# Turning attention probabilities with a scaled diagonal instead of scaling them and turning them by the unit matrix

## The chip, the core and the metric

The kernel runs on one NeuronCore of a Trainium2 chip, as one launch. The metric is the device time of one execution in microseconds (us). Five engines work side by side, each with its own instruction list: TensorE (PE, with its weight loads listed as PEld), VectorE (DVE), ScalarE (ACT), GpSimd (POOL) and SyncE (SP, which only starts DMAs here). They are tied together by semaphores alone.

## What is computed

Two layers work on 2048 rows of 512 numbers (8 batch elements of 256 tokens). In the first, each element writes its new keys and values into a paged cache, and 8 heads attend over a window of 256 positions; then comes an output projection, then a layer in which each token chooses 2 of 8 experts, whose weights are a common matrix plus sparse cells. The second layer is a low-rank adapter followed by another top-2 expert layer with two matrices per expert. The part that matters here, shortened from the reference:

```python
scores = jnp.einsum('bghtd,bgsd->bghts', qg, k_all) * SCALE
scores = jnp.where(allowed[:, None, None, :, :], scores, -jnp.inf)
p = jax.nn.softmax(scores, axis=-1)
o = jnp.einsum('bghts,bgsd->bghtd', p, v_all)
```

All of it is in float32.

## The kernel before

Attention is done in eight periods, one per batch element (B = 0 to 7). A period has 16 units, u = 0 to 15: two tiles of 128 queries times 8 heads. A tile of 128 queries can see at most 384 key positions, so a unit is a score matrix of 128 queries (partitions) by 384 keys. What happens to a unit, in order:

- TensorE multiplies queries by keys into PSUM (`dots`, L814; f32, 64 rows deep).
- VectorE adds the mask, scales, and takes the row extremum (`tops`, L1690, into `msk_s` and `nmx`).
- ScalarE takes the exponential and the sum of each row (`expo`, L1179, into `prob` and `sums`).
- VectorE takes the reciprocal of the sums of two units at once (L1698) and multiplies each row of `prob` by it, one operation per unit (L1701). Both lines are in `scale(B, j)`, which handles the pair of units 2j and 2j+1 and counts the semaphore `s_sc` up by one per unit.
- TensorE turns the 128 x 384 probabilities, three blocks of 128 x 128, into PSUM (`turn_p`, L821): the probabilities are the stationary operand, the unit matrix `ident` the moving one. `turn_pair` does two units.
- ScalarE copies the turned blocks to SBUF (`evac`, L1185, into `prob_t`), and TensorE multiplies them with the values (`mix`, L833).

`prob` has four buffers, used in turn; `expo` of unit u waits until unit u-4 has been turned. Between these steps the engines do the work of neighbouring stages, in an order written out by hand in each engine's `period` function: TensorE projects the next element's queries (`project_q`), turns queries and keys (`turn_q`, `turn_k`), and projects the finished outputs of the element before (`project`, all through `chunks` at L759); VectorE applies the rotary embedding (`rope_q`, L1578 to L1604), builds masks, chooses experts (`choose`, `place0`), and in periods 5 to 7 adds the sparse cells to the common matrix (`add_cells`, L338). TensorE's projections at PSUM bank 0 wait until `rope_q` or a copy has emptied it (semaphore `bc`).

GpSimd has one list for the whole attention: for each element it gathers old keys and values (L627, after `mix` m=3 of the element two before has been counted in `s_pv`), new ones (L636, L651), works out the query scales (L605 to L644), sends routed rows (L657), and between these scatters 32 pieces of sparse cells with addition (L665), each of which waits for the one before it. When all have landed, SyncE loads the sums (`fetch_m`) and VectorE adds them.

`zrow` is an SBUF tile of 128 x 516 zeros. GpSimd clears it at the start (L576). SyncE writes it out behind the last row of each expert's list (`zero_ends`, L341 to L346), in layer one and again in layer two, after the counts of rows are known (semaphore `r_end`, set in `ends`, L1798). Nothing else uses it.

After the attention TensorE goes on into the expert tiles of layer one; VectorE does the rest of the routing between the first of them (`last_routing`, L2013).

Of the kernel before, what the change touches and what calls it, by code (L numbers as in the profile page):

```python
# [10 lines left out]
ALU = mybir.AluOpType  # L11
# [3 lines left out]
P = 128  # L15
NB, T, D = 8, 256, 512
# [3 lines left out]
NH, NG, HD = 8, 4, 64  # L20
# [35 lines left out]
def words(region, off, dims, dt=F32, parts=P):  # L56

    n = int(np.prod(dims))
    a = region[0:parts, off:off + n]
    if dt != F32:  # L60
        a = a.bitcast(dt)
    if len(dims) == 1:
        return a
    names = "abcd"[:len(dims)]
    return a.rearrange(f"p ({' '.join(names)}) -> p {' '.join(names)}",
                       **{c: int(d) for c, d in zip(names[1:], dims[1:])})


def program(nc, d):
    ctx = ExitStack()  # L70
    with ctx:
        def sb(name, shape, dt=F32):
            return ctx.enter_context(nc.sbuf_tensor(name, shape, dt))
# [57 lines left out]
        prob = [words(R2, 5888 + KW * s, [KW]) for s in range(4)]  # L131
# [31 lines left out]
        lora_a = words(R3, 5384 + KC * DG, [KC, P])  # L163
        lora_b = sb("lora_b", [P, DG])
        zrow = sb("zrow", [P, DX])
        end_i = sb("end_i", [P, NE], I32)
        x2_rows = words(R4, 0, [NT, DX])


        ident = sb("ident", [P, P])  # L170
# [55 lines left out]
        rsum = sb("rsum", [P, NH])  # L226
# [46 lines left out]
        ps = ctx.enter_context(nc.psum_tensor("ps", [P, 8, 512], F32))  # L273
# [12 lines left out]
        S = {}  # L286
# [13 lines left out]
        def wait(eng, semaphore, value):  # L300

            if not isinstance(value, int) or value > 0:
                eng.wait_ge(semaphore, value)
# [259 lines left out]
        def _(po):  # L563
# [9 lines left out]
                             pattern=[[-1, P]], channel_multiplier=1)  # L573
            po.drain().then_inc(S["consts"], 1)
            po.memset(zero, 0.0)
            po.memset(zrow[:], 0.0)  # L576
            po.drain().then_inc(S["zero_ok"], 1)
            po.memset(tri[:], 1.0)
            po.memset(ones[:], 1.0)
# [176 lines left out]
        def _(pe):  # L756
# [60 lines left out]
            def turn_p(B, u):  # L817
                wait(pe, S["s_sc"], 16 * B + u + 1)
                wait(pe, S["s_pe"], 16 * B + u - 1)
                for c in range(3):  # L820
                    m = pe.transpose(ps[:, 6 + u % 2, c * P:(c + 1) * P], prob[u % 4][:, c * P:(c + 1) * P], ident[:])  # L821
                m.then_inc(S["s_pt"], 1)

            def mix(B, m, s):
# [52 lines left out]
            def turn_pair(B, j):  # L877
                turn_p(B, 2 * j)
                turn_p(B, 2 * j + 1)
# [512 lines left out]
        def _(ve):  # L1392
            TT, TS, CP = ve.tensor_tensor, ve.tensor_scalar, ve.tensor_copy
# [300 lines left out]
            def scale(B, j):  # L1694

                v = 2 * j
                wait(ve, S["s_exp"], 16 * B + v + 2)
                ve.reciprocal(rsum[:, v % NH:v % NH + 2], sums[:, v:v + 2])  # L1698
                ve.drain()
                for u in (v, v + 1):  # L1700
                    TS(prob[u % 4], prob[u % 4], rsum[:, u % NH:u % NH + 1], None, ALU.mult).then_inc(S["s_sc"], 1)  # L1701

            def row_high(at, x, t, half):
                wait(ve, bk, at[x] + 1)
# [88 lines left out]
            def place0(at, t, b=0):  # L1793
                wait(ve, bk, at["rt"] + 1)
                ve.memset(junk[:, 3:4], 0.0)
                return place(a_rows, t, 0, ps[:, b, 0:2 * NE], ps[:, b, 2 * NE:4 * NE], (bc, 1))

            def ends():  # L1798
                ve.drain()
                CP(end_i[:], run[:])  # L1800
                ve.drain().then_inc(S["r_end"], 1)
# [119 lines left out]
            def period(B, s, mid, first, last):  # L1921
# [10 lines left out]
                if not last:  # L1932
                    outside(B + 1)
                scale(B, 0)
                tops(B, 5)
                scale(B, 1)
                tops(B, 6, 7)
                between(B, 2)
                if not last:
                    rope_q(2 * B + 2, (0,))  # L1940
                    build_mask(0)
                tops(B, 8)
                scale(B, 2)
                if not last:
                    rope_q(2 * B + 2, (1,))
# [67 lines left out]
            def last_routing():  # L2013

                for _ in place0(at, NT - 2, 6):
                    pass
                ends()
                yield
                for ready in tiles(0):
                    if ready in (True, None):  # L2020
                        yield
# [21 lines left out]
            def layer0(h, odd, slots, after, between=()):  # L2043
# [20 lines left out]
                ve.drain()  # L2064
            meta0(0, 0, BOTH)
            listed = last_routing()
            for i in range(EARLY // 2 + 2):
                layer0(i // 2, i % 2, BOTH, BOTH, listed)
# [167 lines left out]
```

## Time and profile before

| | |
|---|---|
| Median of 3 runs | 998.61 us (997.00 to 1004.59) |
| The profiled execution | 1000.8 us |
| Its span | 999.0 us |
| Mean granted TensorE clock | 0.965 |
| PE busy | 941.4 us, 4720 instructions |
| PE weight loads busy | 617.5 us, 4721 |
| DVE busy | 563.4 us, 2456 |
| ACT busy | 400.1 us, 1256 |
| POOL busy | 361.8 us, 475 |

The span runs from the first to the last recorded instruction of the profiled execution. Busy time of PE counts each matmul to its modelled end, and matmuls overlap, so starts tell more than durations. A granted clock of 1.00 is 2.4 GHz, 0.50 is 1.2 GHz; a value between is a mean over a stretch. The first `tops` of the eight periods stand at 96.8, 145.1, 181.6, 224.1, 261.4, 299.6, 343.6 and 389.6 us; the last turn of probabilities starts at 426.4 us.

### The profile page before, as it was taken

To read this page: it belongs to the slowest core of one execution; us is meant where nothing else is said; L and a number is where in the kernel's file an instruction comes from. 1 tells how busy PE (TensorE), PEld (TensorE's weight loads), DVE (VectorE), ACT (ScalarE), POOL (GpSimd) and SP (SyncE) were. 2 spreads that over 40 slices of the span, in tenths; PEclk is the share of its full clock that TensorE was granted. 3 is DMA by queue.
4 is the path that set the end of the run, shared out by engine and by line. 5 is a ranking of instruction groups with operands and counts; after the bars stand their busy time and mean duration, and the time that the engine had idled before them with its cause. 6 is when DMAs were issued, how large, how long until landed. Compare 5 with 4: busy or idle time off the path is not lost.

```text
span 999.0 us, 18622 instructions
## 1 busy us (share of the span) xinstructions
PE 941.4 (94%) x4720; PEld 617.5 (62%) x4721; DVE 563.4 (56%) x2456; ACT 400.1 (40%) x1256; POOL 361.8 (36%) x475
## 2 busy tenths in 40 slices
PE   8999999979987887899999999999999999999997
PEld 3448566646654545554444447888767767767774
DVE  5777859868767989955333433556733333333332
ACT  3643457646665554521111112223524334334332
POOL 3566014567774334043333340333321211211212
PEclk9995699999999999899999999999999999999999
DMA  7863932354438237059988737994844544544431
GB/s 262 263 255 111 357 107 65 87 151 108 122 77 298 73 105 252 22 161 216 228 212 195 193 77 251 356 380 149 245 91 110 119 89 107 122 91 104 105 73 34
DMA packets 82068, 160.39 MB, mean 161 GB/s; under 512 B 17479, under 2 KB 22743, under 8 KB 80464
## 3 DMA queue, kind: packets, MB, share of 16 engines
q1 hardware_dynamic: 45712, 95.39, 29.0%
q0 software_dynamic: 24832, 42.71, 20.8%
q10 hardware_dynamic: 11456, 21.51, 6.7%
q8 instruction: 25, 0.41, 0.2%
q14 instruction: 43, 0.35, 0.1%
HBM read 102.17 MB, written 69.00 MB: 171 GB/s over the span
## 4 chain that ended last, share of the span: by engine, by line
PE 52%; DMA 20%; DVE 10%; issue 7%; POOL 5%; DVEq 3%; SPq 1%; ACT 0%; POOLq 0%; ACTq 0%
PE ps L759 44%; DMA acc<-R,tok_i 9%; DMA m_buf<-tot,cell_i 8%; PE ps L765 3%; DVE R L338 2%; POOL m_buf L665 2%; DMA R<-acc 1%; DVE R L1701 1%; PE ps L833 1%; DMA R<-rows 1%; DMA R<-in_x_t 1%; DMA R<-m_buf 1%; POOL R L627 1%; PE ps L814 1%; DVEq L2064 1%
## 5 line engine op out<-in xcount | busy, mean ns | idle before, releaser
L759 PE MATMUL ps<-R 128*128 128x128 f32 (+4 forms) x2768 | 678.9, 401 | 20.9 <-DVE R L1581 11.8
L759 PEld LDWEIGHTS ps<-R 128*128 128x128 f32 x2768 | 416.8, 193 | 231.8 <-issue 213.9
L729 POOL DMA_INDIRECT out_x<-R,tok_i x39 | 60.6, 1554 | 225.8 <-DVEq L2158 146.3
L1363 ACT ACTIVATE R<-ps,inv_f 128x128 f32<-128x128 f32 x156 | 44.5, 368 | 172.1 <-PE ps L759 172.1
L657 POOL DMA_INDIRECT rows<-R,slot_i x64 | 65.3, 1021 | 128.3 <-DVEq L1790 62.0
L729 POOL DMA_INDIRECT acc<-R,tok_i x39 | 60.6, 1554 | 101.2 <-DVE R L2062 100.6
L1690 DVE CUSTOM_DVE_ANT_0 R<-ps,R,q_scale 128x384 f32<-128x384 f32 x128 | 76.0, 614 | 19.9 <-issue 19.9
L1179 ACT ACTIVATE R<-R,nmx 128x384 f32<-128x384 f32 x128 | 78.1, 615 | 21.1 <-DVE nmx L1690 16.9
L765 PEld LDWEIGHTS ps<-ident,R 128*128 128x128 f32 x440 | 52.7, 143 | 39.2 <-issue 23.9
L765 PE MATMUL ps<-ident,R 128*128 128x128 f32 x440 | 65.9, 280 | 11.2 <-DVE nmx L1690 7.0
L1355 ACT ACTIVATE R<-R 128x2048 f32 x39 | 74.6, 1913 | 2.5 <-issue 2.3
L2153 DVE TENSOR_TENSOR R<-ps,R 128x512 f32<-128x512 f32 x39 | 27.0, 691 | 86.2 <-PE ps L759 86.2
L1185 ACT ACTIVATE R<-ps 128x384 f32<-128x384 f32 x128 | 55.7, 488 | 40.0 <-PE ps L821 39.8
L814 PE MATMUL ps<-R 64*128 64x384 f32 x256 | 59.5, 546 | 12.8 <-DVE nmx L1690 6.2
L665 POOL DMA_INDIRECT m_buf<-tot,cell_i x32 | 51.9, 1621 | 31.1 <-DMA m_buf<-tot,cell_i 27.5
L821 PEld LDWEIGHTS ps<-ident,R 128*128 128x128 f32 x384 | 44.7, 146 | 23.5 <-issue 16.9
L821 PE MATMUL ps<-ident,R 128*128 128x128 f32 x384 | 57.2, 287 | 0.4 <-DVE R L1701 0.2
L833 PE MATMUL ps<-R 128*64 128x256 f32 x384 | 51.9, 408 | 0.8 <-ACT R L1156 0.8
L1701 DVE TENSOR_SCALAR R<-R,rsum 128x384 f32<-128x384 f32 x128 | 49.6, 430 | 5.0
L2027 DVE COPY meta<-R 128x4 f32<-128x4 f32 x78 | 12.8, 213 | 68.2 <-DMA R<-rows 64.6
L814 PEld LDWEIGHTS ps<-R 64*128 64x128 f32 x256 | 25.9, 195 | 36.3 <-issue 16.0
L1291 ACT ACTIVATE R<-ps 128x512 f32<-128x512 f32 x37 | 22.0, 597 | 56.2 <-PE ps L765 45.4
(325 smaller groups left out, 964.4 us busy)
## 6 DMA issues: line engine op xcount, KB each, us to landing
R<-rows SPq DMA_DIRECT2D x78, 258.0 KB, 3.2
R<-in_b SPq DMA_DIRECT2D x39, 256.0 KB, 3.4
m_buf<-R SPq DMA_DIRECT2D x8, 1024.0 KB, 13.1
R<-m_buf SPq DMA_DIRECT2D x16, 512.0 KB, 5.4
R<-in_fc ACTq DMA_DIRECT2D x16, 512.0 KB, 4.3
R<-acc SPq DMA_DIRECT2D x32, 256.0 KB, 5.4
R<-in_fc ACTq DMA_DIRECT2D x8, 1024.0 KB, 9.8
R<-in_x_t SPq DMA_DIRECT2D x4, 1024.0 KB, 9.1
```

The costliest lines, as they stand in the source:

```text
L657: po.indirect_dma_start(out=rows_d, out_offset=bass.IndirectOffsetOnAxis(ap=slot_i[:, c, t:t + 1], axis=0), in_=rows[:, t, :], in_offset=N ...
L665: po.indirect_dma_start(out=d["m_buf"], out_offset=bass.IndirectOffsetOnAxis(ap=cell_i[:, t:t + 1], axis=0), in_=tot[:, t, :], in_offset=N ...
L729: po.indirect_dma_start(out=sums[s], out_offset=bass.IndirectOffsetOnAxis(ap=tok_i[:, s:s + 1], axis=0), in_=rows[s], in_offset=None, boun ...
L759: m = pe.matmul(out, lhs(k), rhs(k), start=(k == 0 and first), stop=(k == KC - 1 and last))
L765: m = pe.transpose(out[:, k * P:(k + 1) * P], src[:, k * P:(k + 1) * P], ident[:])
L814: pe.matmul(ps[:, 2 + u % 4, 0:KW], q_t[s][base:base + 64, jj, qt * P:(qt + 1) * P], k_t[s][base:base + 64, p, qt * P:qt * P + KW], start= ...
L821: m = pe.transpose(ps[:, 6 + u % 2, c * P:(c + 1) * P], prob[u % 4][:, c * P:(c + 1) * P], ident[:])
L833: n = pe.matmul(ps[HD * x:HD * (x + 1), 1, KC // 2 * P * (m % 2):KC // 2 * P * (m % 2 + 1)].rearrange("p (i q) -> p i q", q=P), kv[s][:, q ...
L1179: ac.activation(prob[u % 4], msk_s[u % 4], ACT.Exp, bias=nmx[:, u:u + 1], scale=-1.0, accum_out=sums[:, u:u + 1]).then_inc(S["s_exp"], 1)
L1355: ac.activation(fc1_s[s], fc1[:, :, e, :], ACT.Copy).then_inc(S2["k_w"][s], 1)
L1690: ve.tensor_tensor_reduce(out=msk_s[u % 4], in0=ps[:, 2 + u % 4, 0:KW], in1=mask[:, u // NH, :], scale=q_scale[:, B % 2, u:u + 1], scalar= ...
L1701: TS(prob[u % 4], prob[u % 4], rsum[:, u % NH:u % NH + 1], None, ALU.mult).then_inc(S["s_sc"], 1)
```

## The change

The probabilities stay unscaled. In place of `prob` scaled on VectorE and turned by `ident`, TensorE multiplies the unscaled block with a diagonal matrix that holds the inverse sums of that unit's 128 rows: out = prob^T x diag(1/sum). VectorE makes the diagonals for two units in one operation, from `ident` and the two columns of `rsum`, both broadcast, and counts `s_sc` up by two. The four diagonals (`over`, 4 x 128 columns) lie in the memory of `zrow`, so `zrow` is no longer cleared at the start by GpSimd but by VectorE in `last_routing`, after all turns of the attention are counted in `s_pt` and ahead of `ends()`. `pe.transpose` becomes `pe.matmul`.

```diff
@@ -163,6 +163,7 @@
         zrow = sb("zrow", [P, DX])
+        over = words(zrow, 0, [4, P])
@@ -573,7 +574,6 @@
             po.memset(zero, 0.0)
-            po.memset(zrow[:], 0.0)
             po.drain().then_inc(S["zero_ok"], 1)
@@ -818,7 +818,8 @@
                 for c in range(3):
-                    m = pe.transpose(ps[:, 6 + u % 2, c * P:(c + 1) * P], prob[u % 4][:, c * P:(c + 1) * P], ident[:])
+                    m = pe.matmul(ps[:, 6 + u % 2, c * P:(c + 1) * P], prob[u % 4][:, c * P:(c + 1) * P], over[:, u % 4, :],
+                                  start=True, stop=True)
                 m.then_inc(S["s_pt"], 1)
@@ -1697,8 +1698,8 @@
                 ve.reciprocal(rsum[:, v % NH:v % NH + 2], sums[:, v:v + 2])
                 ve.drain()
-                for u in (v, v + 1):
-                    TS(prob[u % 4], prob[u % 4], rsum[:, u % NH:u % NH + 1], None, ALU.mult).then_inc(S["s_sc"], 1)
+                TT(over[:, v % 4:v % 4 + 2, :], ident[:].unsqueeze(1).broadcast_to([P, 2, P]),
+                   rsum[:, v % NH:v % NH + 2].unsqueeze(2).broadcast_to([P, 2, P]), ALU.mult).then_inc(S["s_sc"], 2)
@@ -2014,6 +2015,8 @@
                 for _ in place0(at, NT - 2, 6):
                     pass
+                ve.wait_ge(S["s_pt"], 16 * NB)
+                ve.memset(zrow[:], 0.0)
                 ends()
```

## Rows read from the trace of the kernel before

**Rows 1.** The page, chain that ended last: shares of the span by line

```profile
PE ps L759 44%; DMA acc<-R,tok_i 9%; DMA m_buf<-tot,cell_i 8%; PE ps L765 3%; DVE R L338 2%; POOL m_buf L665 2%; DMA R<-acc 1%; DVE R L1701 1%; PE ps L833 1%; DMA R<-rows 1%; DMA R<-in_x_t 1%; DMA R<-m_buf 1%; POOL R L627 1%; PE ps L814 1%; DVEq L2064 1%
```

**Rows 2.** Busy time by stretch: length, engines (instructions), clock, DMA; periods 1, 2, late

```profile
145.10:181.60 36.50, 35.69 (x205) 23.06 (x203) 31.61 (x141) 24.70 (x90) 16.46 (x25) 1.00 0.39 116
181.60:224.10 42.50, 36.85 (x203) 22.89 (x201) 31.89 (x149) 24.25 (x89) 24.33 (x30) 1.00 0.37 91
...
314.00:426.00 112.00, 92.62 (x482) 57.89 (x483) 101.81 (x390) 56.90 (x190) 33.26 (x53) 0.92 0.39 137
```

**Rows 3.** Groups by line and shape: busy us, mean ns, idle before

```profile
L814 PE MATMUL ps<-R 64*128 64x384 f32 x256 | 59.5, 546 | 12.8 <-DVE nmx L1690 6.2 <-issue 5.1 <-ACT R L1156 1.5
L821 PE MATMUL ps<-ident,R 128*128 128x128 f32 x384 | 57.2, 287 | 0.4 <-DVE R L1701 0.2 <-ACT R L1185 0.2
...
L338 DVE TENSOR_TENSOR R<-R 128x512 f32<-128x512 f32 x32 | 33.1, 1081 | 5.0 <-DMA R<-m_buf 4.9
...
L1894 DVE TENSOR_TENSOR R<-masks,tile_io 128x240 f32<-128x240 f32 x2 | 0.8, 408 | 0.2
```

**Rows 4.** Timeline of PE in period 1: start, us, operation, count

```profile
161.26 0.82 PE L821 MATMUL ps<-ident,R 128*128 128x128 f32 x6
161.92 3.68 PE L759 MATMUL ps<-R 128*128 128x512 f32 x8
165.53 1.56 PE L814 MATMUL ps<-R 64*128 64x384 f32 x8
```

**Rows 5.** Timeline of PE in the last expert layer

```profile
769.99 14.18 PE L759 MATMUL ps<-R 128*128 x80
784.00 1.04 PE L765 MATMUL ps<-ident,R 128*128 128x128 f32 x8
784.88 1.45 PE L759 MATMUL ps<-R 128*128 x3
```

**Rows 6.** Timeline of DVE in period 1: one pair of scalings and what follows

```profile
153.10 0.75 DVE L1701 TENSOR_SCALAR R<-R,rsum 128x384 f32<-128x384 f32 x2
153.78 0.61 DVE L1690 CUSTOM_DVE_ANT_0 R<-ps,R,q_scale 128x384 f32<-128x384 f32 x1
```

**Rows 7.** Timeline of PE: operations behind a wait, [idle before, what ended it]

```profile
224.80 0.52 PE L765 MATMUL ps<-ident,R 128*128 128x128 f32 x2 [4.37 <-DVE nmx L1690]
...
262.11 0.66 PE L765 MATMUL ps<-ident,R 128*128 128x128 f32 x4 [0.60 <-DVE nmx L1690]
...
291.43 0.66 PE L788 MATMUL ps<-ident,R 128*128 128x128 f32 x4 [2.29 <-DMA R<-new_kv,new_idx]
...
317.42 3.53 PE L759 MATMUL ps<-R 128*128 128x256 f32 x8 [5.07 <-DVE R L1581]
```

**Rows 8.** Waits of PE, 318 to 426 us: total us, times, longest

```profile
PE ps L759 <- DVE R L1581: 11.2, 4, 5.1
PE ps L814 <- DVE nmx L1690: 5.9, 4, 2.6
```

**Rows 9.** Timelines of POOL (gathers of old keys) and PE (a mix)

```profile
157.43 1.04 POOL L627 DMA_INDIRECT R<-in_kv_pool,old_idx  x1 [23.13 <-PE ps L833]
...
269.60 1.52 PE L833 MATMUL ps<-R 128*64 128x256 f32 x12
...
277.79 1.02 POOL L627 DMA_INDIRECT R<-in_kv_pool,old_idx  x1 [0.30 <-issue]
```

**Rows 10.** Timeline of DVE: the first addition of cells

```profile
313.97 2.05 DVE L338 TENSOR_TENSOR R<-R 128x512 f32<-128x512 f32 x2 [4.92 <-DMA R<-m_buf]
```

**Rows 11.** Busy time by stretch: period 0, and behind the first wait of rows 7

```profile
96.80:145.10 48.30, 45.42 (x213) 27.68 (x210) 30.34 (x127) 21.64 (x82) 8.73 (x20) 0.73 0.70 241
...
225.00:228.00 3.00, 3.00 (x10) 2.48 (x9) 2.21 (x13) 2.70 (x9) 2.24 (x3) 0.50 0.21 30
```

**Rows 12.** Timeline of POOL: clearing the zero rows, and the next wait

```profile
4.40 0.53 POOL L576 MEMSET zrow<- 128x516 f32 x1
...
21.48 0.20 POOL L605 TENSOR_SCALAR nw_x<-ss 128x8 f32<-128x8 f32 x1 [14.11 <-ACT R L1132]
```

## The prediction

> **What bounds the kernel now.** The chain of waits read by line [rows 1] gives the order of reading. Its largest piece, L759, is mostly the expert layers, which the edit does not touch; the pieces at L665 (the scatter of cells, with its DMA), L338 (adding the cells to the weights) and L1701 (scaling the probabilities) lie in the attention, and the edit acts there. So the table by stretches comes next. Attention takes eight periods, 96.8 to about 433 us. Period 1 is 36.50 us long and PE is busy for 35.69 of them, DVE for 31.61; period 2 is 42.50 us long with 36.85 of PE; from 314 to 426 us PE is busy 92.62 of 112 us and DVE 101.81 [rows 2]. The reader is to see three regimes: PE back to back early, PE waiting for POOL in the middle, DVE ahead of everything at the end. The PE timeline names the waits: 4.37 us at 224.8, ended by the row maximum (it needs the query scales of POOL), 2.29 us at 291.4, ended by a gather of POOL, 5.07 us at 317.4, ended by DVE's rope [rows 7]; DVE itself sat 4.92 us before that, waiting for the summed cells [rows 10].
>
> **The product on PE.** Removed are 384 turns of a 128 x 128 block by the unit matrix, one MATMUL record each; added are 384 f32 products of the same shape. The 128 score products of the kernel (16 units in each of 8 periods) stand as 256 records [rows 3]: an f32 product is two records, a turn one. What a record takes is read from starts, since ends overlap: six turns from 161.26 to 161.92, 0.11 us each; eight 512-column records from 161.92 to 165.53, 0.45 each [rows 4]. In the expert loop 80 product records, 16 of 512 and 64 of 128 columns, start at 769.99 and the eight turns behind them at 784.00; less 16 x 0.45 that leaves 6.8 us, 0.106 each, and the eight turns take 0.88, again 0.11 [rows 5]. So a record costs the same in both forms and the edit adds one per block: 0.66 us for a pair of heads, 42.2 us for 64 pairs, if nothing hid it. Each weight load is doubled too; the loop's loads, one per 128-column record, are hidden at that pace.
>
> The trace's ratio is two [rows 4, 5]. The Trainium skill (TensorE: Matmul & The Clock Gate, Terms) calls the transpose mode four times faster for FP32; by that factor the added work would be 3 x 0.11 x 384 = 127 us instead of 42, an estimate. No row here shows more than two records for an f32 product.
>
> **The scaling on DVE.** Removed are two multiplications of 128 x 384 per pair: first start to next operation 0.68 us, 0.75 to the last end [rows 6]. Added is one TENSOR_TENSOR of 2 x 128 columns with both inputs broadcast. Nearest rows: the broadcast compare of 240 columns at 408 ns, and, as the dear end, half of the strided 512-column add at 1081 ns, 0.54 us [rows 3]. I take 0.43, by the 240-column row, whose form it shares; with the same 0.07 overlap 0.36 us. Saved: 0.32 us per pair, 20.5 in all (13.5 at the dear end). The first head's turn may start no earlier than before, as one operation now signals both heads; the second no longer waits for its own. The reciprocal stays.
>
> **The zero rows.** POOL loses 0.53 us at 4.40 us and later waits 14.11 us for ScalarE [rows 12]: nothing. DVE gets a memset of 516 columns, about 0.5 us, in the first expert tile; the routing signal that POOL waits for goes out before it, the wait for the turns is long met, and behind it stands only the second tile's result, which POOL takes after four sends of rows. The zero rows' DMAs on SP wait for far later signals. Nothing, at most 0.5 us.
>
> **The sum, along PE.** *To 224 us* 24 pairs cost 15.8. Idle PE besides the 4.37 is 1.3 us in period 2, 0.8 in period 1 [rows 2] and 48.30 - 45.42 = 2.9 in period 0 [rows 11]; I let 3 of these take delay. PE is then 12.7 late. POOL's own chain starts at 157.43 when PE's last mix of period 0 releases it [rows 9]; eight pairs precede that, so it moves by about 4.7 us and no more, its waits being for its own scatters. The 4.37 us thus vanishes: 8.3. Behind it PE ran 225 to 228 at clock 0.50 [rows 11]; with no pause I give 1.7 us of that back: 6.6. *To 317 us* 18 pairs cost 11.9; the 2.29 and two small waits of 0.6 go: 15.0. There the 5.07 goes as well, since PE comes later than the cells (10 us or so, against 4.7 for POOL): 9.9. The eight records at 317.42 took 3.53 us at half clock; half of it returns: 8.1. *From 314 to 426 us* 22 pairs: +14.5 on PE, -7.0 on DVE. PE's waits for DVE in this stretch are 11.2 less the 5.1 already used, 6.1, and 5.9 at the score products [rows 8]. All used up, PE ends at 8.1 + 14.5 - 12.0 = +10.6; DVE alone would end at 8.1 - 7.0 = +1.1. The mean clock of 0.92 [rows 2] means 18 us at half speed, 9 us lost, 1.8 of it counted; it comes after such waits [rows 7, 11], and I let about half of the remaining 7, 3.5, return. That gives **+7 us** at the end of attention, between +1 and +11. Behind it PE goes straight on into the expert layers, so it is passed on whole: the profiled execution, 1000.8 us (span 999.0), becomes 1007.8; it lay 2.2 above the median of 998.6, so the median becomes **1005.6**. No change and a change under 1% (10 us) can't be told apart with such measurements.
>
> **Rivals.**
> *POOL falls back with PE.* POOL's gather for period b+1 needs the last mix of period b-1. In period 4 the mix ends at 271.12 and POOL comes to its gather at 277.79 [rows 9], a lead of 6.7. By the sum PE is 6.6 + 8 x 0.66 - 0.6 = 11.3 late there and POOL 4.7: a difference of 6.6. Should PE lose a little more, POOL's chain moves with it, and the waits of 4.4, 2.3 and 1.2 and the slow stretch of 1.7 stay: 9.6 more, 1015. Chance 0.25.
> *The clock.* In period 0 the mean clock is 0.73 over 48.30 us [rows 11]: 26 us at 1.2 GHz, 13 lost. If products kept TensorE at 2.4 GHz where turns let it fall, these 13 and the other 3.5 would come back: 7 - 16.5, **989**, faster. It decides where period 0's product pairs border on a slow stretch. Against it: period 1 has as many turns and stood at 1.00 [rows 2]. The Trainium skill (TensorE: Matmul & The Clock Gate, Part 4) says that a transpose does not count as busy in the way a matmul does; the trace neither shows nor excludes it. Chance 0.08.
> *One record.* If the product came out as one record, PE would be unchanged and only DVE's 7 us in the late stretch would show: 992. The score products' count speaks against it. Chance 0.04.
> *Four records.* With three added per block, 127 us raw less the some 35 that the sum hides: 1098. Rows 4 and 5 speak against it; this is the Trainium skill's factor named above. Chance 0.02.
>
> **The numbers.** The forecast holds 0.61, between 1000 and 1010. The range reaches down to the edge of the one-record case and up past the POOL case: 993 to 1016; clock and four records and some of each tail, about 0.2, stay outside. Slower by over 1% (above 1008.6): nearly all of the POOL case, four records and the upper sixth of the forecast, 0.36. Faster by over 1%: most of the clock case, 0.07. Within 1%: 0.57.
>
> **What would show it.** 768 records at L821 in place of 384, and about 1.3 us from the start of a pair to the next product; one TENSOR_TENSOR of 128 x 256 at about 0.43 us; the PE waits at 225, 291 and 317 gone; POOL's start about 5 us later and still no wait for PE at the gathers of elements 3 to 5; the end of attention some 7 us later. A POOL wait for a mix, or PE slow again behind 317 us, would mean the upper cases; a clock near 1.0 in period 0 the lower one.

## The result and the profile after

The changed kernel takes 1010.9 us (median of 20 runs) beside 1003.9 for the kernel before (20 runs): a ratio of **1.0079, 95% interval 1.0059 to 1.0099**. It is slower by 0.8%, under the 1% that was taken as the bound of no change. The profiled execution took 1006.89 us with a span of 1005.1, against 1000.8 and 999.0: +6.1. Single executions of one kernel differ by up to 7 us either way, so what follows rests on the ratios for the whole; positions within the traces serve for the steps, and each trace is one execution.

The groups by line and shape (busy us, mean ns, idle before) answer to [rows 3, 6]:

```profile
L821 PE MATMUL ps<-zrow,R 128*128 128x128 f32 x768 | 102.5, 284 | 0.7 <-DVE zrow L1701 0.7
...
L1701 DVE TENSOR_TENSOR zrow<-ident,rsum 128x256 f32<-128x256 f32 x64 | 27.3, 427 | 5.1 <-issue 0.4
...
L2019 DVE MEMSET zrow<- 128x516 f32 x1 | 0.5, 488 | 0.3 <-issue 0.3
```

The records have doubled, 384 to 768; the diagonal of a pair takes 427 ns. The PE timeline of period 1 and of the place where PE used to wait at 224.80 answer to [rows 4, 7]:

```profile
161.81 1.56 PE L814 MATMUL ps<-R 64*128 64x384 f32 x8
163.30 1.60 PE L821 MATMUL ps<-zrow,R 128*128 128x128 f32 x12
164.74 1.89 PE L759 MATMUL ps<-R 128*128 128x256 f32 x8
166.47 1.50 PE L821 MATMUL ps<-zrow,R 128*128 128x128 f32 x12
167.81 3.60 PE L759 MATMUL ps<-R 128*128 128x512 f32 x8
...
226.24 1.56 PE L814 MATMUL ps<-R 64*128 64x384 f32 x8 [0.73 <-issue]
227.73 1.60 PE L821 MATMUL ps<-zrow,R 128*128 128x128 f32 x12
229.17 1.89 PE L759 MATMUL ps<-R 128*128 128x256 f32 x8
```

From the start of a pair to the operation behind it PE now takes 1.34 to 1.54 us in this period, where it took 0.66 to 0.81, depending on what follows. Like beside like it is 1.34 instead of 0.66 ahead of the eight records of 512 columns [rows 4] (the pair at 166.47) and 1.44 instead of 0.71 ahead of eight of 256: 0.68 to 0.73 more. Behind the score products at 226.24, PE goes on without the 4.37 us of before. The busy time by stretch, one row for each of the eight periods (length, busy time of PE, its loads, DVE, ACT and POOL, granted clock), answers to [rows 2, 11]:

```profile
96.20:147.10 50.90, 48.53 (x245) 31.57 (x242) 27.80 (x119) 21.85 (x82) 10.09 (x21) 0.75 0.65 229
147.10:187.60 40.50, 39.77 (x244) 27.58 (x244) 29.41 (x137) 24.51 (x88) 17.66 (x26) 1.00 0.31 87
187.60:228.00 40.40, 39.67 (x244) 27.49 (x244) 29.29 (x146) 24.44 (x88) 25.21 (x31) 1.00 0.38 94
228.00:268.40 40.40, 39.67 (x244) 27.49 (x244) 24.88 (x124) 24.43 (x88) 28.14 (x34) 1.00 0.46 128
268.40:308.80 40.40, 39.67 (x244) 27.49 (x244) 24.98 (x122) 24.44 (x88) 26.97 (x35) 1.00 0.32 81
308.80:351.30 42.50, 41.77 (x258) 29.46 (x258) 32.79 (x131) 25.42 (x90) 19.94 (x29) 1.00 0.59 213
351.30:395.90 44.60, 42.25 (x249) 28.75 (x248) 39.15 (x157) 24.66 (x88) 19.81 (x28) 1.00 0.46 157
395.90:439.30 43.40, 39.06 (x255) 28.92 (x254) 32.49 (x128) 21.75 (x57) 6.34 (x7) 1.00 0.27 87
```

Before, the lengths were 48.3, 36.5, 42.5, 37.3, 38.2, 44.0, 46.0 and 43.5. Four periods are now alike to 0.1 us, with PE busy for all but 0.73 of each: PE sets the pace there. Summed over attention, PE is busy 330.4 us instead of 300.1 (+30.3) and idle 12.7 instead of 36.2 (-23.5); the difference is the 6.8 us that attention grew by. The granted clock moved too. Behind period 0 the kernel before stood at a mean of 0.96, the changed kernel at 1.00 (first line before, second after):

```profile
143.06:433.06 290.00, 256.68 (x1386) 161.14 (x1387) 231.46 (x987) 166.35 (x592) 142.53 (x187) 0.96 0.41 125
145.40:439.35 293.95, 283.58 (x1735) 198.18 (x1736) 213.49 (x930) 170.78 (x592) 144.08 (x187) 1.00 0.41 124
```

That is some 10 us of clock that came back (10.2 before the rounding), an upper estimate, as it holds only where the clock set PE's pace. The expert layers add nothing.

The waits of PE, 96 to 440 us (total, times, longest), answer to [rows 8]:

```profile
PE ps L814 <- issue: 5.1, 7, 0.7
PE ps L814 <- DVE nmx L1691: 3.8, 4, 1.4
PE ps L814 <- ACT R L1157: 1.5, 2, 0.8
PE ps L834 <- ACT R L1157: 0.8, 1, 0.8
PE ps L759 <- DVE R L1582: 0.7, 2, 0.6
PE ps L821 <- DVE zrow L1701: 0.7, 1, 0.7
...
```

The waits of 4.37, 2.29 and 5.07 us are gone. How the delay grew and was paid back is read from the starts of PE's score products (L814, eight records each), the same piece of work in both traces:

| piece of work | before | after | shift |
|---|---|---|---|
| period 0, first score products | 96.29 | 95.22 | -1.1 |
| period 1, first | 143.06 | 145.40 | +2.3 |
| period 2, first | 178.05 | 185.81 | +7.8 |
| period 3, first (ahead of the 4.37 us wait) | 215.68 | 226.24 | +10.6 |
| period 3, second (behind it) | 228.85 | 234.55 | +5.7 |
| period 4, first | 256.76 | 266.65 | +9.9 |
| period 5, third (ahead of the 5.07 us wait) | 309.98 | 323.49 | +13.5 |
| period 5, fourth (behind it) | 325.06 | 333.02 | +8.0 |
| period 6, first | 339.10 | 347.62 | +8.5 |
| period 7, first | 384.55 | 391.21 | +6.7 |
| end of attention (16 records of L759) | 433.06 | 439.35 | +6.3 |

By the first row the changed kernel's trace enters attention 1.1 us earlier, so from the first score products to the end the delay grew by 7.4 us (6.8 by the stretches above, which begin at the first row maximum).

POOL's gathers and scatters, from its timeline, answer to [rows 9]; the last scatter of cells (L665) stood at 299.78 before:

```profile
161.18 1.04 POOL L627 DMA_INDIRECT R<-in_kv_pool,old_idx  x1 [28.27 <-PE ps L834]
...
284.74 1.03 POOL L627 DMA_INDIRECT R<-in_kv_pool,old_idx  x1 [0.30 <-issue]
...
306.59 1.63 POOL L665 DMA_INDIRECT m_buf<-tot,cell_i  x1 [0.27 <-issue]
```

### The profile page after: what moved, and what is told of

The parts are those of the page before. It is cut to its first block, busy times and chain, and to the rows that moved or that the text cites. A ratio compares the mean times of both kernels' runs of the same rounds, so it can differ in the third digit from the quotient of the medians.

```text
span 1005.1 us, 19326 instructions
## 1 busy us (share of the span) xinstructions
PE 972.7 (97%) x5104; PEld 658.6 (66%) x5105; DVE 544.0 (54%) x2393; ACT 405.3 (40%) x1256; POOL 364.0 (36%) x474
## 4 chain that ended last, share of the span: by engine, by line
PE 70%; DMA 10%; DVE 8%; issue 5%; POOL 2%; DVEq 2%; ACT 1%; ACTq 1%; SPq 1%; POOLq 0%
PE ps L759 49%; DMA acc<-R,tok_i 9%; PE ps L821 7%; PE ps L834 4%; PE ps L814 3%; PE ps L765 3%; DVE R L339 2%; DMA R<-rows 1%; PE ps L771 1%; PE ps L1053 1%; DVEq L2067 1%; PE ps L1055 1%; PE ps L788 1%; DVE R L1691 1%; DVE zrow L1701 1%
## 5 line engine op out<-in xcount | busy, mean ns | idle before, releaser
L759 PE MATMUL ps<-R 128*128 128x128 f32 (+4 forms) x2768 | 675.2, 399 | 7.5 <-DVE R L2065 2.2
L759 PEld LDWEIGHTS ps<-R 128*128 128x128 f32 x2768 | 414.7, 192 | 216.0 <-issue 200.7
L1364 ACT ACTIVATE R<-ps,inv_f 128x128 f32<-128x128 f32 x156 | 44.6, 368 | 173.7 <-PE ps L759 173.7
L821 PEld LDWEIGHTS ps<-zrow,R 128*128 128x128 f32 x768 | 94.2, 195 | 21.4 <-issue 17.7
L821 PE MATMUL ps<-zrow,R 128*128 128x128 f32 x768 | 102.5, 284 | 0.7 <-DVE zrow L1701 0.7
L1186 ACT ACTIVATE R<-ps 128x384 f32<-128x384 f32 x128 | 61.0, 489 | 57.6 <-PE ps L821 57.5
L765 PEld LDWEIGHTS ps<-ident,R 128*128 128x128 f32 x440 | 52.6, 143 | 31.9 <-issue 23.6
L765 PE MATMUL ps<-ident,R 128*128 128x128 f32 x440 | 65.2, 278 | 4.7 <-DMA R<-rows 2.7
L814 PE MATMUL ps<-R 64*128 64x384 f32 x256 | 56.1, 535 | 10.4 <-issue 5.1
L665 POOL DMA_INDIRECT m_buf<-tot,cell_i x32 | 51.9, 1622 | 35.0 <-DMA m_buf<-tot,cell_i 30.8
L834 PE MATMUL ps<-R 128*64 128x256 f32 x384 | 49.8, 395 | 0.9 <-ACT R L1157 0.8
L814 PEld LDWEIGHTS ps<-R 64*128 64x128 f32 x256 | 24.7, 194 | 32.3 <-issue 15.3
L1164 ACT ACTIVATE R<-ps 128x64 bf16<-128x64 f32 x128 | 26.6, 254 | 44.9 <-PE ps L759 44.9
```

What stands on the lines that cost most here:

```text
L665: po.indirect_dma_start(out=d["m_buf"], out_offset=bass.IndirectOffsetOnAxis(ap=cell_i[:, t:t + 1], axis=0), in_=tot[:, t, :], in_offset=N ...
L759: m = pe.matmul(out, lhs(k), rhs(k), start=(k == 0 and first), stop=(k == KC - 1 and last))
L765: m = pe.transpose(out[:, k * P:(k + 1) * P], src[:, k * P:(k + 1) * P], ident[:])
L814: pe.matmul(ps[:, 2 + u % 4, 0:KW], q_t[s][base:base + 64, jj, qt * P:(qt + 1) * P], k_t[s][base:base + 64, p, qt * P:qt * P + KW], start= ...
L821: m = pe.matmul(ps[:, 6 + u % 2, c * P:(c + 1) * P], prob[u % 4][:, c * P:(c + 1) * P], over[:, u % 4, :], start=True, stop=True)
L834: n = pe.matmul(ps[HD * x:HD * (x + 1), 1, KC // 2 * P * (m % 2):KC // 2 * P * (m % 2 + 1)].rearrange("p (i q) -> p i q", q=P), kv[s][:, q ...
```

## The experiments

The theory that stood on trial: the product costs one more record per block, 0.11 to 0.12 us, on PE; POOL's chain (and the summed cells behind it) had left PE waiting, and these waits take most of it up; behind 314 us the cheaper operation on DVE pays some back.

### The cost alone: products by the unit matrix

```diff
 # kernel before
-m = pe.transpose(ps[...], prob[u % 4][...], ident[:])
+m = pe.matmul(ps[...], prob[u % 4][...], ident[:], start=True, stop=True)
```

> The kernel before with each turn issued as an ordinary f32 product by the unit matrix (two records in place of one); the scaling on DVE stays. Theory (a record costs 0.11 us in both forms; the waits for POOL and for the summed cells take up the early part; behind 314 us DVE sets the end): up to the sixth period the delays are those of the changed kernel (first score products of the periods +2.0, +5.9, +3.9, +7.0, +9.2 us), behind it DVE keeps the 7 us that the changed kernel saves there, so attention ends at +9 to +13 instead of +6.3 and the run is 9 to 13 us above the kernel before. Rival 1, the saving on DVE is worth nothing (PE alone sets the end): +6, the same as the changed kernel. Rival 2, DVE's saving counts in all 64 pairs: +20 or more.

Measured: 1014.3 us, ratio 1.0094 (1.0063 to 1.0125), +9.4. Periods 0 to 5 follow the changed kernel to within half a microsecond (period 6 starts at 351.30 and 351.35); the last two are where they part:

```profile
351.30:398.50 47.20, 43.93 (x250) 30.07 (x249) 41.45 (x166) 24.87 (x89) 18.61 (x28) 0.96 0.44 148
398.50:443.40 44.90, 40.35 (x253) 29.39 (x253) 34.95 (x137) 21.66 (x58) 6.29 (x7) 0.96 0.26 84
```

47.2 and 44.9 us instead of 44.6 and 43.4, and attention ends at 443.4 instead of 439.35. So the theory's place holds: what DVE saves counts in the last two periods, 4.0 us in these traces. Not all of it need be DVE's time as such: the clock there is 0.96 where the changed kernel has 1.00, and 0.04 of the 92.1 us are up to 3.7 us, an estimate; the pauses of PE and the clock behind them are not told apart here. The ratios of the two kernels, 1.0094 and 1.0079, overlap and do not show it by themselves.

### Is it the record or the kind of record: turns issued twice

```diff
 # kernel before, for each of the three blocks
+for _ in range(2):
     m = pe.transpose(ps[...], prob[u % 4][...], ident[:])
```

> The kernel before with every turn by the unit matrix issued twice into the same place: as many records more as the product brings, none of them a product. Theory (the cost is that of one more record, whatever its form): 9 to 13 us above the kernel before, the same as the products by the unit matrix within 2 us, with the granted clock of the periods the same. Rival, products hold TensorE's clock where turns let it fall: the granted clock in periods 0 and 3 to 7 stays below 1.00 here, as before the change, and this kernel is 3.5 to 16 us slower than the one with products.

Measured: 1013.7 us, ratio 1.0095 (1.0066 to 1.0124), the same as the products by the unit matrix. Its profiled execution was the fastest of its seven (1007.7), owing to period 0 at a mean clock of 0.90, so only the later periods are read:

```profile
142.30:182.30 40.00, 39.27 (x245) 26.79 (x244) 32.49 (x141) 24.51 (x88) 17.70 (x26) 1.00 0.33 90
182.30:222.30 40.00, 39.27 (x244) 26.80 (x243) 31.97 (x153) 24.44 (x88) 25.26 (x31) 1.00 0.40 95
222.30:262.30 40.00, 39.27 (x245) 26.79 (x244) 28.03 (x133) 24.43 (x88) 27.62 (x35) 1.00 0.47 126
```

40.0 us a period against 40.4 with products: a turn's record is 0.4 / 8 = 0.05 us per pair cheaper, and the clock is 1.00 through periods 1 to 6 though turns alone were added. The rival of the clock falls: among the other products of this kernel it makes no difference to the clock whether the added records are products or turns.

### The saving alone: the diagonal made and not used

```diff
 # changed kernel
-m = pe.matmul(ps[...], prob[u % 4][...], over[:, u % 4, :], start=True, stop=True)
+m = pe.transpose(ps[...], prob[u % 4][...], ident[:])
```

> The changed kernel with the product taken back: the diagonal of inverse sums is made on DVE and the probabilities are turned unscaled by the unit matrix (the result leaves out the division by the row sums). Theory (DVE's 0.32 us per pair count only behind 314 us, where DVE sets the end; before that POOL's chain does): no shift of the periods up to the sixth (within 2 us), then -4 to -7 us at the end of attention, the run 4 to 7 us below the kernel before. Rival 1, DVE's saving is worth nothing anywhere: within 1.5 us of the kernel before. Rival 2, it counts in all pairs: -15 to -20 us.

Measured: 1000.6 us, ratio 0.9955 (0.9925 to 0.9986), -4.5. Attention ends at 429.06 instead of 433.06, -4.0. The start of period 6 is at 343.33, where it was 343.61: nothing is gained up to there, and periods 6 and 7 take 43.9 and 41.9 us instead of 46.0 and 43.5. The mean clock of these two periods is 0.96 and 0.92 here, 0.96 and 0.88 before, so little of this is clock. The theory holds; of the 20.5 us that the forecast summed for DVE, 4 reach the end.

### The new form in the last three periods alone, and in the first five alone

```diff
 # both forms in one kernel; the condition is B >= 5, in the other kernel B < 5
+if B >= 5:
     pe.matmul(ps[...], prob[u % 4][...], over[:, u % 4, :], ...)   # DVE: diagonal
+else:
+    pe.transpose(ps[...], prob[u % 4][...], ident[:])              # DVE: two scalings
```

> The new form (diagonal on DVE, product on PE) in the periods 5 to 7 alone, the old form in the periods 0 to 4. Theory: period 5 starts where it did before, the wait for the summed cells at 317 us stays (about 5 us) so that the first products of period 5 are partly hidden by it; the periods 6 and 7 gain 1 to 2 us as they did in the changed kernel (its delay fell from 9.2 to 6.3 us there): -2 to +3 us against the kernel before. Rival, the late stretch is bound by PE once the form is changed (+14.5 us of records, nothing hidden but PE's waits for DVE): +6 us or more, as much as the changed kernel as a whole.

Measured: 1002.9 us, ratio 0.9986 (0.9962 to 1.0010). Attention ends at 433.20, 0.1 us behind the kernel before; the wait at 317 us stands, at 3.65 us, and periods 5 to 7 take 45.7, 44.9 and 43.5 us instead of 44.0, 46.0 and 43.5. This was the one version that might have beaten both kernels. It beats the changed one (the intervals 0.9962 to 1.0010 and 1.0059 to 1.0099 lie apart), and no gain on the kernel before can be measured: in the late stretch the new form is free, and no more.

This run shows one thing besides. Its first five periods have the form of the kernel before, yet the wait of 4.37 us at 224.80 [rows 7] is not in them. That wait goes back to one scatter of cells that landed late: POOL stood 5.64 us for it, and so wrote the query scales late, at 223.81 (first fence, before). Here a late landing of the same kind comes 37 us further on, and PE goes through at 221.36 without a wait (second fence).

```profile
218.02 1.57 POOL L665 DMA_INDIRECT m_buf<-tot,cell_i  x1 [5.64 <-DMA m_buf<-tot,cell_i]
...
223.81 0.26 POOL L644 TENSOR_SCALAR q_scale<-nw_y 128x16 f32<-128x16 f32 x1
```

```profile
221.36 1.56 PE L814 MATMUL ps<-R 64*128 64x384 f32 x8
...
255.46 1.66 POOL L665 DMA_INDIRECT m_buf<-tot,cell_i  x1 [7.06 <-DMA m_buf<-tot,cell_i]
```

PE waits 4.07 us at 250.08 for a gather and 2.65 at 262.32 for a row maximum instead. The last scatter is issued at 299.78 before and at 299.31 here. So between these two traces the end of POOL's chain held, and the place of each single wait did not.

> The new form in the periods 0 to 4 alone, the old form in the periods 5 to 7. Theory: period 5 starts 8 to 9 us late as in the changed kernel, DVE then no longer waits for the summed cells (4.9 us) but has its full scaling work again and sets the end: +3 to +6 us against the kernel before, with the granted clock of the last two periods below 1.00 as before the change. Rival, the delay at the start of period 5 is passed on whole: +8 to +10 us.

Measured: 1013.1 us, ratio 1.0090 (1.0055 to 1.0126), +9.0: **a miss**, and the rival's number. The delay at the start of period 5, 9.2 us, is passed on whole, and attention ends 11.1 us late, at 444.16. DVE's timeline in period 5 and the stretches tell why:

```profile
315.40 0.42 DVE L1713 COPY R<-ps 128x256 f32<-128x256 f32 x1 [3.44 <-PE ps L759]
...
322.12 2.08 DVE L339 TENSOR_TENSOR R<-R 128x512 f32<-128x512 f32 x2 [0.39 <-DMA R<-m_buf]
```

```profile
308.80:353.10 44.30, 40.14 (x222) 26.14 (x221) 35.40 (x141) 24.63 (x90) 20.05 (x29) 0.96 0.57 204
353.10:400.70 47.60, 40.30 (x201) 24.61 (x199) 41.40 (x165) 24.47 (x89) 18.79 (x28) 0.93 0.43 146
400.70:444.20 43.50, 35.99 (x195) 23.40 (x196) 34.92 (x137) 20.78 (x57) 6.33 (x7) 0.92 0.28 87
```

DVE did lose its 4.92 us of waiting for the cells [rows 10] (0.39 is left), but it got to the first addition of cells 8 us later, at 322.12 instead of 313.97. It had stood 3.44 us for a row of the output projection (L759 on PE, copied by L1713), since PE was the late one. The wait was no reserve: it changed its name. Beside the products by the unit matrix, which run in all eight periods and end attention at 443.38, it shows more: with DVE's full work, the products of the last three periods cost nothing. In these periods the records are hidden behind PE's waits for DVE. The profiled execution of this run was the slowest of its six (1019.99 us); its positions stand for the steps, and the size is the ratio's.

### With the waits taken away: no scatters of cells

```diff
 # POOL, in both kernels: the 32 scatters and their waits left out
-if t:
-    po.wait_ge(S["mscat"], 16 * t)
-po.indirect_dma_start(out=d["m_buf"], ..., compute_op=ALU.add).then_inc(S["mscat"], 16)
 # DVE: the wait for them left out; SP waits for the cleared buffer instead
-sp.wait_ge(S["mscat"], 16 * ST)
+sp.wait_ge(S["zdone"], 16 * 11)
```

> The kernel before without the 32 indirect DMAs that scatter the sparse cells and without the waits for them (the cells are left out of the result); the other work of POOL stays. Theory (PE waited for POOL's chain and DVE for the summed cells, which is what hid the product's cost): the waits of 4.4, 2.3 and 5.1 us of PE and the stretches at half clock behind them go, so the third to sixth period come to 36.5 to 39 us each instead of 42.5, 37.3, 38.2 and 44.0; attention and the run end 10 to 16 us earlier than in the kernel before. Rival (those waits lie beside other limits of the same length): within 4 us of the kernel before.

> The changed kernel with the same 32 scatters left out. Theory: it hardly waits for POOL or for the cells any more, so it loses nothing but small waits: -3 to +1 us against the changed kernel, with periods of 40.4 us as there; against the kernel before without the scatters it is then +14 to +20 us, more than twice the +6.8 of the full pair at the end of attention. Rival (the product's cost is hidden by something other than the waits for POOL and the cells, such as overlap on PE or the clock): the difference between the two kernels without scatters stays at +5 to +9 us.

Measured: the kernel before becomes 983.4 us, ratio 0.9789 (0.9757 to 0.9821); the changed kernel 1008.5, ratio 1.0044 (1.0019 to 1.0070) to the same kernel before with its scatters. In the kernel before, the third to sixth period are the first fence, in the changed kernel the second:

```profile
180.40:217.40 37.00, 35.13 (x196) 21.78 (x195) 31.61 (x154) 23.68 (x89) 13.40 (x25) 1.00 0.39 123
217.40:251.90 34.50, 33.77 (x194) 21.24 (x193) 27.42 (x130) 23.40 (x88) 13.78 (x25) 1.00 0.40 122
251.90:286.70 34.80, 34.07 (x196) 21.54 (x195) 27.52 (x130) 23.68 (x88) 13.77 (x25) 1.00 0.59 201
286.70:327.40 40.70, 37.12 (x210) 23.63 (x208) 35.25 (x142) 24.73 (x91) 16.31 (x25) 1.00 0.36 126
```

```profile
187.40:227.80 40.40, 39.67 (x243) 27.52 (x243) 29.13 (x142) 24.41 (x88) 13.94 (x25) 1.00 0.35 110
227.80:268.30 40.50, 39.77 (x244) 27.61 (x244) 25.06 (x126) 24.41 (x88) 13.96 (x25) 1.00 0.38 123
268.30:308.70 40.40, 39.67 (x244) 27.50 (x244) 24.95 (x126) 24.41 (x88) 13.95 (x25) 1.00 0.54 185
308.70:351.20 42.50, 41.77 (x258) 29.47 (x258) 32.70 (x131) 25.40 (x90) 16.65 (x25) 1.00 0.29 100
```

Before, the periods shrink from 42.5, 37.3, 38.2 and 44.0 to 37.0, 34.5, 34.8 and 40.7; attention ends 14.6 us earlier, at 418.45, and the profiled execution is 15.6 us shorter (985.17 against 1000.8; the medians are 20.5 apart, as the profiled execution before lay 3.1 below its median and this one 1.7 above). In the changed kernel every period from the second to the seventh is as long as with scatters, to 0.2 us. So the same edit costs 25 us (1008.5 - 983.4) where nothing waits for the scatters, and 7 to 8 where PE and DVE do. Part of the cost is hidden here too, as in the kernel before without scatters PE still waits for DVE, 7.8 us ahead of its projections and 6.1 ahead of score products. The theory gave 14 to 20, the rival 5 to 9: the direction is settled, the size was taken too small. The end of attention alone differs by 21.4 us (445.45 against 424.05, at the same product with `selb`).

### More records, once the waits are used up

```diff
 # changed kernel, for each of the three blocks
+for _ in range(2):
     m = pe.matmul(ps[...], prob[u % 4][...], over[:, u % 4, :], start=True, stop=True)
```

> The changed kernel with every product issued twice into the same place: four records per block instead of two, 768 more. Theory (the waits are used up by the change, so further records come in whole): 768 x 0.12 = 92 us on PE, of which at most the 3 to 5 us of waits left in the last two periods and some of period 0 are hidden: +84 to +92 us on the changed kernel, each full period 40.4 + 11.5 = 51.9 us; POOL falls back with PE or not, it makes no difference. Rival 1 (a third of the cost stays hidden as it did for the first record, 45 us of records for 7): +30 or less. Rival 2 (POOL falls back with PE and its waits return on top): +95 or more.

Measured: 1080.7 us, ratio 1.0763 (1.0721 to 1.0804), +70 on the changed kernel. Short of the theory's 84 to 92, far from either rival. Period 0, the first full one and the last listed are

```profile
96.10:150.80 54.70, 52.23 (x318) 38.47 (x315) 27.92 (x123) 22.35 (x82) 8.51 (x21) 0.88 0.60 211
150.80:201.90 51.10, 50.37 (x340) 38.22 (x340) 29.39 (x135) 24.71 (x88) 21.28 (x28) 1.00 0.28 70
...
408.40:460.60 52.20, 51.47 (x348) 39.26 (x348) 39.46 (x159) 24.90 (x89) 19.69 (x28) 1.00 0.41 135
```

A full period grows by 10.7 us, 96 records of 0.11: whole, as the theory had it, at 0.11 rather than 0.12 us. What else is missing lies at both ends. Period 0 grows by 3.8 only; its stretch has 73 records more (318 instead of 245), which would be 8 us at that price, and a mean clock of 0.88 instead of 0.75. Period 6 grows by 7.6, of whose missing 3.1 us 1.6 are PE's idle time (2.35 us to 0.73), and period 7 by 8.1. The waits of PE and of POOL behind period 0 decide on the second rival:

```profile
PE ps L814 <- issue: 4.4, 6, 0.7
```

```profile
POOL R L627 <- PE ps L835: 107.4, 6, 34.0
...
```

POOL does fall back with PE here, six times, 107 us in all, and PE has no wait for POOL or DVE left behind period 0. A late POOL costs something only where it comes out behind PE again.

## Why the prediction was right, and where its steps were not

The number, 1005.6 on the basis of the runs shown then, is 0.7% above that median; measured is 0.79%. The profiled execution was forecast at 1007.8 and took 1006.89. The mechanism held: one record more per block, half of it taken up by PE's waits, and the delay at the end of attention passed on whole. Not every step did, and that the number came so close is partly luck, as two errors in the late stretch cancelled.

**The price of a record** held. 768 records; [rows 4, 5] gave 0.11 us each, and a pair grew by 0.68 to 0.73 us like beside like instead of 0.66: 44 to 47 us raw for 64 pairs instead of 42.2. The term is 3 to 11% too small, since a product's record takes a little more than a turn's (1.34 to 1.44 us for 12 are 0.11 to 0.12 each; the twice-issued turns gave 40.0 us a period against 40.4). The rivals of one record and of four fell with the count. The Trainium skill (TensorE: Matmul & The Clock Gate, Terms) has the transpose mode four times faster for FP32; the trace differs, a factor of 2.0 (1.34 / 0.66 and 1.44 / 0.71 us).

**The diagonal on DVE** held: 427 ns against 0.43 us. The memset of the zero rows took 0.49 us and moved nothing.

**The sum to 224 us** was forecast at 12.7 us late ahead of the wait and 6.6 behind it; measured are 10.6 and 5.7. The step held better than that. The forecast counted 24 pairs, but only 22 lie between the first score products and that piece of work, and the changed kernel entered attention 1.1 us early. The delay grew by 11.7 us there; 22 pairs at 0.70 are 15.4, so 3.7 were hidden where the forecast let 3 go. What was luck is the wait itself. The forecast took the 4.37 us at 224.80, and the 2.29 at 291.4, as fixed places, while the run with the new form in the last three periods shows a kernel with the same first five periods that waits elsewhere. The sum came out all the same because the end of POOL's chain hardly moved between those two traces.

**POOL's chain** is the step that failed in its size. It began 3.75 us late (4.7 forecast), but did not stay there: the gather for element 5 is 6.95 us late (284.74 against 277.79 in [rows 9]), and the last scatter 6.8. The scatters waited 30.8 us for one another's landing instead of 27.5, single ones as long as 6 us (5.6 before). It is not chance alone: from its first gather to that for element 5 the chain took 123.6 us here, 123.3 with the products by the unit matrix and 123.5 with the new form in the early periods, and 120.4 to 121.1 in the three traces with the old turns there. In the first three the late landings stand at the same places, near 190, 231 and 271 us, so they go with the timing of the engines. That the scatters' transfers meet others there is argued and not shown. The rival of POOL falling back with PE did not decide all the same: PE's last mix ahead of that gather ended at 281.61, 3.1 us ahead of POOL. The forecast's own margin, 6.7 - 6.6 us, was closer than that, because it held POOL still.

**To 317 us** the forecast was 15.0 late ahead of the wait and 8.1 behind; measured 13.5 and 8.0. The 5.07 us wait of PE is gone, as forecast, but not for the reason given, that PE comes later than the cells: DVE came to its additions 8 us late too, and was waited for no longer because PE was as late. The run with the new form in the first five periods showed what was wrong with the reason.

**The late stretch** was forecast from 8.1 to +7 and went from 8.0 to +6.3. Two of its terms were wrong, in opposite ways. From behind the 5.07 us wait to the end of attention, before and after:

```profile
325.06:433.06 108.00, 91.87 (x501) 58.20 (x501) 92.36 (x363) 56.05 (x186) 34.05 (x53) 0.94 0.34 114
333.02:439.35 106.33, 98.90 (x628) 70.69 (x628) 85.84 (x341) 57.87 (x186) 36.05 (x54) 1.00 0.34 117
```

The records came as forecast, 21 pairs at 0.70, 14.7 us (14.5 for 22 pairs). But PE's idle time fell from 16.1 to 7.4 us, by 8.7 where the forecast used up 12.0 of waits for DVE. And the clock went from 0.94 to 1.00, up to 6.5 us by 0.06 of 108 where 3.5 were allowed. 14.7 - 8.7 - 6.5 is -0.5, measured -1.7, forecast -1.0. So two steps were mis-sized by some 3 us each, the waits that were taken as used up whole and the clock of which half was kept back, and they cancelled.

DVE's 7.0 us stood in the bound "DVE alone would end at +1.1". As a saving they came out as 4.0, by the run with the diagonal alone. The changed kernel also ends attention 4.0 us earlier than the products by the unit matrix and 4.8 earlier than the new form in the early periods alone, but part of these two is the clock, 1.00 against 0.92 to 0.96. The bound was too low, since DVE and PE hand work to each other there and a late PE makes DVE wait; with DVE's old work the delay was passed on whole and grew to 11.1.

**The clock** as a rival for period 0 did not come: 0.73 became 0.75. The Trainium skill (TensorE: Matmul & The Clock Gate, Part 4) says that transposes do not count as busy as matmuls do; among this kernel's other products that made no difference here, as the turns issued twice stood at 1.00 through periods 1 to 6 and the ratio was that of the products.

**What hid the cost** is PE's idle time and the clock behind it. Of 44 to 47 us of added records, PE's idle time in attention took 23.5 (36.2 us, of which 12.7 is left) and the clock up to 10; 6.8 was passed on, and some 5 us are not accounted for. How much of it the waits for POOL's scatters are is shown by the pair without them: the edit costs 25 us there against 7. The rest is the waits for DVE, read from the traces. Once this is used up, further records come in at 10.7 us per period.

## What to carry to other kernels

An idle engine gives its time away once. Price the added records in full, walk along the bound engine, let each wait and the slow clock behind it take their part, and then say what is left: here a kernel that looks 0.8% slower has lost what a shorter POOL chain could give, since without the scatters the kernel before takes 983 us and the changed one 1008. And a saving on the engine that the bound one waits for is worth its time only in the stretch where that wait stands.

A wait in front of an engine with a fixed order is not a reserve for the work behind it. When its neighbour comes late, the wait can go over to the neighbour's product (4.92 us for the cells became 3.44 us for a row of PE), and the delay passes through.

## What the runs showed of the hardware

A 128 x 128 block of f32 turned through the unit matrix takes one record of 0.11 us at full clock; as a product it takes two of 0.11 to 0.12. Behind the pause of 4.37 us the granted clock was 0.50 [rows 11], the lower of its two levels; in four of the later periods of the kernel before the mean was 0.88 to 0.96, and with the pauses filled by added work, turns or products, it was 1.00 in nearly all. In period 0 the mean clock differed from run to run (0.75 in the changed kernel, 0.88 with its products doubled, 0.90 with turns issued twice); what sets it there was not found.

An indirect scatter with addition on POOL mostly landed in time for the next one to wait 2 us or less, but in each of the eight traces with scatters at least one of the 32 kept the next waiting for 5.3 to 7.1 us. Where the engines kept the same time it came at the same place (190.4, 190.4 and 190.6 us in the changed kernel, with the products by the unit matrix, and with the new form in the early periods); in two with the old turns there, whose chains on POOL began 1.1 us apart, it came at 218.02 and at 255.46.
